# A fused graph-attention and expert kernel: a second place for the transposed queries, and the second block's queries computed in the first half pass

### Which function is being tuned?

```python
# x: (3327, 256) f32, adj: (3327, 3327) bool; padded to 26 tiles of 128 tokens
def gnn(neuron_states, adjacency, Wq, Wk, Wv):          # neuron_states = layernorm(x)
    q = neuron_states @ Wq.T
    k = neuron_states @ Wk.T
    v = neuron_states @ Wv.T
    mask = adjacency.T
    scores = jnp.where(mask, q @ k.T, -1e30)
    attn = jnp.where(mask, jax.nn.softmax(scores, axis=1), 0.0)
    return attn @ v
x = x + gnn(layernorm(x), adj, Wq, Wk, Wv)
x = x + ffn(layernorm(x), router_w, w1, b1, w2, b2)      # softmax router, top 2, gated, 64 slots of 256 tokens
```

### What does the change do?

`qT_hi` and `qT_lo` become twice as large, and the blocks of 512 queries alternate between the two places. The space comes from a smaller reserve for GpSimd's own DMA (`dynamic_dma_scratch_size=1024`); the kernel issues its DMAs from the SyncE queue. The second block's queries (block 1) are made in half pass 0, after steps 7 and 9, with their high parts on ScalarE in steps 8 and 10 and their low parts on VectorE in steps 9 and 11. The queries of block 2 and later stay where they were. The transposes of units 2 to 7 go to the banks of `attn_ps` in place of the `qr_ps` banks.

```diff
-        qT_hi = sb("qT_hi", [P, KC * Q], F32R)
-        qT_lo = sb("qT_lo", [P, KC * Q], F32R)
+        qT_hi = sb("qT_hi", [P, 2 * KC * Q], F32R)
+        qT_lo = sb("qT_lo", [P, 2 * KC * Q], F32R)
...
-        q_wide = [s[:].rearrange("p (k q) -> p k q", k=KC) for s in (qT_hi, qT_lo)]
+        def q_wide(blk):
+            at = blk % 2 * KC * Q
+            return [s[:, at:at + KC * Q].rearrange("p (k q) -> p k q", k=KC) for s in (qT_hi, qT_lo)]
...
         def prep_ps(u):
-            ps = route_ps if u % 2 == 0 else shift_ps[:] if u == 1 else q_ps
+            if u < 2:
+                ps = (route_ps, shift_ps[:])[u]
+            else:
+                ps = attn_ps[u % 2] if u < 8 else (route_ps, q_ps)[u % 2]
             return ps.rearrange("p (k b) -> p k b", k=KC)
...
         def query_out(blk, part):
-            return q_ps if part == 0 else max_ps[:] if blk == 0 else score_ps[0][:]
+            return q_ps if part == 0 else (max_ps[:], route_ps)[blk] if blk < 2 else score_ps[0][:]
...
# TensorE
-                if u == 3:
-                    pe.wait_ge(q_split, parts_of_queries(0))
+                if u in (8, 9):
+                    pe.wait_ge(q_split, parts_of_queries(1))
...
             def queries(b, part):
-                if part == 0:
-                    if b >= 3:
-                        pe.wait_ge(attn_taken, 2 * b - 2)
-                    else:
-                        pe.wait_ge(xnT_split, UNITS - 1)
+                if b == 1:
+
+                    pe.wait_ge(xnT_split, 4)
+                elif part == 0:
+                    pe.wait_ge(attn_taken, 2 * b - 2)
                 else:
                     pe.wait_ge(masked, UNITS * b + UNITS - 1)
                 query_part((b + 1) // 2, part)
...
-                if b % 2 == 1 and b < WIDE and u == 10:
+                if s in (7, 9):
+                    queries(1, s // 2 - 3)
+                if b % 2 == 1 and 3 <= b < WIDE and u == 10:
                     queries(b, 0)
-                if b % 2 == 1 and b < WIDE - 1 and u == 12:
+                if b % 2 == 1 and 3 <= b < WIDE - 1 and u == 12:
                     queries(b, 1)
...
# ScalarE
-                    act.wait_ge(scores_ready, 2 * UNITS * blk)
-                    dst, src = q_wide[0][:, part], ps
+                    at_least(act, scores_ready, 2 * UNITS * blk if blk > 1 else 0)
+                    dst, src = q_wide(blk)[0][:, part], ps
...
-                if u == 12 and b % 2 == 1 and b < WIDE:
+                if s in (8, 10):
+                    query_hi(1, s // 2 - 4)
+                if u == 12 and b % 2 == 1 and 3 <= b < WIDE:
                     query_hi((b + 1) // 2, 0)
...
# VectorE
+                if s in (9, 11):
+                    query_lo(1, s // 2 - 4)
                 if u == 12 and b % 2 == 1 and b < WIDE:
                     keep_max(s)
-                    query_lo((b + 1) // 2, 0)
-                    if b < WIDE - 1:
+                    if b >= 3:
+                        query_lo((b + 1) // 2, 0)
+                    if 3 <= b < WIDE - 1:
                         query_lo((b + 1) // 2, 1)
...
-    nc = _bacc.Bacc("TRN2", target_bir_lowering=False, num_devices=1)
+    nc = _bacc.Bacc("TRN2", target_bir_lowering=False, num_devices=1, dynamic_dma_scratch_size=1024)
```

More of the change, by code:

```diff
@@ L702, in scores @@
                             mm = split_product(score_ps[0][:, cols], (xnT_hi[:, k, 0:P], xnT_lo[:, k, 0:P]),
-                                               (q_wide[0][:, k, cols], q_wide[1][:, k, cols]), k == 0, k == KC - 1)
+                                               (q_wide(0)[0][:, k, cols], q_wide(0)[1][:, k, cols]), k == 0, k == KC - 1)
                     mm.then_inc(scores_ready, 1)
@@ L706, in scores @@
                 n = W // len(key_tiles(s))
-                parts = q_wide if b < WIDE else q_narrow[0]
+                parts = q_wide(b // 2) if b < WIDE else q_narrow[0]
                 for i, m in enumerate(key_tiles(s)):
@@ L964, in query_hi @@
                 if blk == 0:
-                    dst, src = q_wide[0][:, :, part * B:(part + 1) * B], ps.rearrange("p (k b) -> p k b", k=KC)
+                    dst, src = q_wide(0)[0][:, :, part * B:(part + 1) * B], ps.rearrange("p (k b) -> p k b", k=KC)
                 elif blk < WIDE // 2:
-                    act.wait_ge(scores_ready, 2 * UNITS * blk)
-                    dst, src = q_wide[0][:, part], ps
+                    at_least(act, scores_ready, 2 * UNITS * blk if blk > 1 else 0)
+                    dst, src = q_wide(blk)[0][:, part], ps
                 else:
@@ L1167, in query_lo @@
                     cols = slice(part * B, (part + 1) * B)
-                    lo(q_wide[1][:, :, cols], ps.rearrange("p (k b) -> p k b", k=KC), q_wide[0][:, :, cols]) \
+                    lo(q_wide(0)[1][:, :, cols], ps.rearrange("p (k b) -> p k b", k=KC), q_wide(0)[0][:, :, cols]) \
                         .then_inc(q_split, 1)
                 elif blk < WIDE // 2:
-                    lo(q_wide[1][:, part], ps, q_wide[0][:, part]).then_inc(q_split, 1)
+                    lo(q_wide(blk)[1][:, part], ps, q_wide(blk)[0][:, part]).then_inc(q_split, 1)
                 else:
```

### Where does the old version spend its time?

One profiled execution on the slowest core, in us unless ns is written; L12 is line 12 of the kernel. 1 busy time (PEld: TensorE's weight loads), 2 busy tenths in 40 slices (PEclk: granted clock), 3 DMA queues, 4 the chain that ended last, 5 costly groups with the idle time before them and its releaser, 6 DMA issues.

```text
span 709.2 us, 11439 instructions
## 1 busy us (share of the span) xinstructions
PE 695.5 (98%) x4062; PEld 604.1 (85%) x4062; DVE 507.6 (72%) x961; ACT 341.7 (48%) x636; POOL 342.4 (48%) x334
## 2 busy tenths in 40 slices
PE   6989999999999999999999999999999999999998
PEld 5668888888888888888888888888989999999998
DVE  6996676767677688777868887876888554474745
ACT  3666444444534353443534444343456945565562
POOL 3859475754837456662757457374665500000000
PEclk9999999999999999999999999999999999999999
DMA  8201101120111102011111201122032722222111
GB/s 267 40 24 34 53 19 45 34 78 30 32 44 64 60 20 74 25 54 44 35 61 33 90 19 30 46 68 86 16 112 96 268 91 88 77 90 76 61 45 46
DMA packets 32073, 45.70 MB, mean 64 GB/s; under 512 B 3984, under 2 KB 17040, under 8 KB 32016
## 3 DMA queue, kind: packets, MB, share of 16 engines
q1 hardware_dynamic: 32016, 44.97, 19.8%
HBM read 31.33 MB, written 13.63 MB: 63 GB/s over the span
## 4 chain that ended last, share of the span: by engine, by line
PE 91%; DVE 3%; issue 2%; POOL 2%; DMA 1%; ACT 0%; SPq 0%; DVEq 0%; POOLq 0%
PE attn_ps L637 14%; PE attn_ps L639 14%; PE attn_ps L638 14%; PE score_ps L637 12%; PE score_ps L639 12%; PE score_ps L638 12%; DVE ring L1185 1%; POOL pT_lo L574 1%; PE max_ps L637 1%; PE max_ps L639 1%; PE max_ps L638 1%; PE qr_ps L770 1%; PE qr_ps L772 1%; PE qr_ps L771 1%; PE shift_ps L637 1%
## 5 line engine op out<-in xcount | busy, mean ns | idle before, releaser
L574 POOL TENSOR_TENSOR pT_lo<-ring,pT_hi 128x512 fp32r<-128x512 f32 x163 | 211.6, 1304 | 199.7 <-ACT ring L996 199.6
L995 ACT ACTIVATE pT_hi<-ring 128x512 fp32r<-128x512 f32 x169 | 106.2, 628 | 239.9 <-DVE ring L1299 219.3
L1185 DVE SCALAR_TENSOR_TENSOR ring<-edges_sb,score_ps 128x512 f32<-128x512 uint8 x169 | 115.6, 684 | 108.9 <-PE score_ps L639 100.6
L637 PE MATMUL score_ps<-qT_hi,xnT_hi 128*128 128x512 f32 (+1 forms) x470 | 168.2, 358 | 1.8 <-DVE ring L1185 1.3
L639 PE MATMUL score_ps<-qT_hi,xnT_lo 128*128 128x512 f32 (+1 forms) x470 | 166.1, 353 | 0.0
L638 PE MATMUL score_ps<-qT_lo,xnT_hi 128*128 128x512 f32 (+1 forms) x470 | 165.5, 352 | 0.0
L637 PE MATMUL attn_ps<-pT_hi,xn_hi 128*128 128x512 f32 (+1 forms) x364 | 142.0, 390 | 1.6 <-POOL pT_lo L574 1.6
L639 PE MATMUL attn_ps<-pT_hi,xn_lo 128*128 128x512 f32 (+1 forms) x364 | 136.8, 376 | 0.0
L638 PE MATMUL attn_ps<-pT_lo,xn_hi 128*128 128x512 f32 (+1 forms) x364 | 136.7, 376 | 0.0
L996 ACT ACTIVATE ring<-ring 128x512 f32<-128x512 f32 x169 | 104.0, 616 | 0.0
L637 PEld LDWEIGHTS score_ps<-qT_hi,xnT_hi 128*128 128x128 f32 x470 | 88.3, 188 | 17.3 <-issue 4.5
(11 more groups left out here) (203 smaller groups left out, 1036.8 us busy)
## 6 DMA issues: line engine op xcount, KB each, us to landing
edges_sb<-in_edges SPq DMA_DIRECT2D x26, 256.0 KB, 2.7
xhatT_out<-r_sb SPq DMA_DIRECT2D x26, 256.0 KB, 2.4
edges_sb<-in_edges SPq DMA_DIRECT2D x13, 320.0 KB, 2.9
x<-in_x SPq DMA_DIRECT2D x13, 256.0 KB, 2.8
x_out<-x SPq DMA_DIRECT2D x13, 256.0 KB, 2.1
qT_hi<-xhatT_out SPq DMA_DIRECT2D x13, 256.0 KB, 2.7
qT_lo<-xhatT_out SPq DMA_DIRECT2D x13, 256.0 KB, 3.0
ring<-x_out SPq DMA_DIRECT2D x13, 256.0 KB, 5.1
```

The lines of the kernel that those rows point to most:

```text
L574: g.tensor_tensor(pT_lo[:, h % 3], slot(h), pT_hi[:, h % 3], ALU.subtract).then_inc(probs_split, 1)
L637: pe.matmul(out_ps, lhs[0], rhs[0], start=start, stop=False)
L995: a.activation(pT_hi[:, h % 3], slot(h), ACT.Exp, scale=1 / TINY).then_inc(exp_hi_out, 1)
L1185: v.scalar_tensor_tensor(out=slot(s), in0=edges_here, scalar=1.0, in1=score_ps[s % 2][:], op0=ALU.subtract, op1=ALU.add).then_inc(masked, 1)
```

### How fast was the old version?

| what | before |
|---|---|
| median of 3 runs | 710.57 us (710.53 to 711.29) |
| the profiled execution's own time | 711.04 us |
| its span in the trace | 709.2 us |
| granted TensorE clock | 1.00 throughout |
| TensorE matmul busy | 695.5 us (98%) |
| VectorE busy | 507.6 us (72%) |
| ScalarE busy, GpSimd busy | 341.7 us (48%), 342.4 us (48%) |
| chain that ended last | PE 91%, DVE 3%, issue 2%, POOL 2% |
| 20 to 30 us: PE, DVE busy of 10.00 us | 9.28, 9.83 |
| 40 to 50 us: PE, DVE busy of 10.00 us | 7.79, 9.78 |
| 70 to 80 us: PE, DVE busy of 10.00 us | 10.00, 5.59 |

### Faster or slower?

Run time stayed within half a per cent, down by 0.35%.

The change took 708.37 us (median of 7 runs, 707.79 to 708.75) against 710.57 us before (7 runs, 710.37 to 711.40): a ratio of 0.9965, with a 95% interval of 0.9955 to 0.9975 (the two medians alone give 0.9969, inside that interval). The profiled execution took 708.6 us, its span is 706.8 us, and the granted clock was 1.00.

The account below looks back on a forecast made before the run. Half pass 0 was taken as bound by VectorE, and TensorE as running without pause from about 50 us. 1.02 - 2.78 = -1.76 us, with little taken off for the narrow fit, gave 708.9 us, range 708.2 to 710.4 us.

Parts of the forecast that it names:

- The matmuls, 2.78 us: Half pass 1: taking out two parts of block 1's queries saves TensorE 1.39 us each, 2.78 us in all.
- No wait at the change of blocks: Step from block to block: nothing more is counted as gain, since no wait for queries stood there before.
- A low part costs 0.51 us between mask and maximum: VectorE, steps 9 and 11: mask to maximum grows from 0.71 to 1.22 us, 0.51 us per low part.
- The fit of TensorE's work into half pass 0: Half pass 0: the moved matmuls fit narrowly; step 10's scores ready at about 37.1 us, wanted at about 37.5 us.
- the 1.02 us of VectorE: Half pass 0, bound by VectorE: two added low parts at 0.51 us each lengthen the whole by 1.02 us.
- The sum: Whole kernel: VectorE's added 1.02 us less TensorE's removed 2.78 us gives -1.76 us.
- The way to a slower kernel that was named: Half pass 0: late transposes delay splits and masks, costing 2.78 plus 1.02 us, ending at 711.6 us; slower by over 0.2%: 0.07.

### Why the gain was larger than forecast

**The main cause.** Twelve matmuls of TensorE left a stretch in which TensorE runs without a pause, half pass 1, and went into half pass 0, where VectorE is the limit and TensorE had idle time. In the trace the stretch from the first values to the first scores of half pass 2 shrank from 32.19 to 29.28 us, by 2.91 us. Issuing the same twelve matmuls again in half pass 1, with all else of the change kept, brought that stretch back to 32.19 us and the time to 711.34 us against 708.37 us. The gain of these matmuls is larger than what VectorE pays for its added work in half pass 0, and that price came out at about half of what was forecast, as is told below. Putting the queries back to their old steps and keeping the second place, the new banks and the smaller reserve gave 710.74 us, ratio 0.9999.

**The matmuls, 2.78 us: right in kind, 0.13 us too low.** The forecast took 1.39 us for a part (six of the twelve matmuls) from the start of its first matmul to the start of the one behind it. The rest up to 2.91 us is in the pitch of the matmuls that stayed: in the 10 us from 70 us on, a matmul started 0.233 us behind the one ahead of it before the change, 0.229 us with it, and 0.233 us again where the twelve were issued again. So the slower pitch comes with them; why is not shown.

**No wait at the change of blocks: right.** It was said that nothing is to be won there, as no wait for queries stands there before. Repeating the matmuls alone brought back all of the 2.91 us, though the split of the queries on ScalarE and VectorE stayed away from the end of half pass 1.

**A low part costs 0.51 us between mask and maximum: right.** A low part is VectorE's subtraction that makes the low half of the split queries; two of them were moved into half pass 0. Mask to maximum took 1.19 us with one between, against 0.71 and 0.70 us, so it cost 0.48 us in step 9 and 0.49 us in step 11. That is less than its pitch of 0.61 us, because it runs in the time for which the maximum waits for the mask anyway. Where two low parts stood back to back, the second cost 0.60 us.

**The fit of TensorE's work into half pass 0: right, and as narrow as it was said.** VectorE's masks in steps 8 to 12 followed the operation ahead of them as closely as before the change (0.34 us, or 0.59 to 0.60 us). The scores of step 10 ended at 37.14 us and were masked at 37.55 us, where 37.1 and 37.5 were forecast. In the run with both low parts in step 11, where VectorE asked for the scores of step 10 earlier, it got them 0.2 us late.

**That the 1.02 us of VectorE reach the end in full: wrong.** This is the term of the sum that was mis-sized: 0.48 us reached it. The forecast treated half pass 0 as bound by VectorE alone up to the first values, since VectorE was busy 9.83 of 10 us. But a busy VectorE can be one that is blocked. The first `max_cols`, the small operation on 128x4 elements behind the first column maxima (`tile_max`), took 1.17 us before the change and ended with GpSimd's split of `xn` (44.62 and 44.59 us), which is GpSimd's making of the low half of the tokens (`xn_lo`). On that split, not on VectorE's work, hung the shift under the exponentials, the exponentials and the first values. GpSimd's chain begins with the last statistics of the tokens in step 10, and only one of the two low parts is ahead of them. So GpSimd was put back by 0.52 us and VectorE by 1.01 us, and VectorE's extra 0.5 us went into time that it had spent blocked: `max_cols` shrank to 0.68 us. With GpSimd's split held back until `max_cols` was done, `max_cols` took 0.17 us in either kernel, and the change then cost 0.94 us up to the first values. With both low parts ahead of the last statistics `max_cols` took 1.15 us and 0.51 us of the gain was gone in the trace (709.16 us). With both behind them the time was no better than the change's (708.40 us): VectorE was then the later of the two, and `max_cols` took 0.17 us.

The Trainium skill, page SBUF — State Buffer, section Who interferes with whom, says of VectorE and GpSimd: "Whoever issues first gets the shared pair for the whole instruction; the other fully blocks (not throttle)", and counts `tensor_scalar` among VectorE's operations that can take the shared pair. By that rule `max_cols`, a tensor_scalar from SBUF to SBUF begun during GpSimd's operation, is held until that operation is over; the traces agree: it ended 0.03 us behind it before the change and 0.04 us with it. The same section says that `tensor_reduce` never contends here: `tile_max` takes 0.69 us during GpSimd's two `xn_lo` (42.73 us before the change) and 0.68 us in a later half pass where GpSimd is idle (201.06 us), which agrees.

**The sum.** Forecast: 1.02 - 2.78 = -1.76 us. Shown by the trace: 0.48 - 2.91 = -2.43 us from the first mask to the first mask of half pass 2, and -2.47 us to the last mask. Of the 0.67 us between -1.76 and -2.43 us, 0.54 us are VectorE's term and 0.13 us TensorE's. The medians are 2.20 us apart and the ratio's interval spans 1.8 to 3.2 us, so this division rests on the traces. The way to a slower kernel that was named, transposes made late by the queries and with them the splits and the masks, did not occur, as the masks show.

### What carries over to other kernels?

Move work from the stretch where its engine is the limit to one where another engine is, and price both sides by pitches from the trace: the engine's next start, not the duration of the row. Before a stretch is called bound by a busy engine, look for a tiny operation with a long duration on its path; it may be blocked by a neighbour whose own chain then sets the time, and work added to the first engine behind the start of that chain can be free until that engine is again the later of the two. Here 0.48 of 0.94 us reached the end. An addition between two operations where the second waits for the first costs less than its own pitch.

### What did the runs show of the hardware?

- An operation of VectorE on 128x4 elements took 0.17 us alone and up to 1.17 us when it began during an operation of GpSimd on 128x510 elements; it ended with that operation. The profile shows this as busy time of VectorE, not as a wait. The kernel before has 13 such operations, one on 128x2 elements: the five that began while GpSimd was idle took 0.17 us each, the eight that began during one of its operations 0.43 to 1.17 us.
- It goes the other way too: held back behind `max_cols`, GpSimd's split began at 43.51 us, during VectorE's maximum of `ring` and `block_max` (two operands in SBUF, 43.34 to 44.04 us), and took 1.68 us in place of 1.29 us. The Trainium skill, page SBUF — State Buffer, section Who interferes with whom, states that a VectorE instruction with two SBUF inputs contends with a GpSimd instruction that reads SBUF; the 0.39 us here agree with it.
- A wait of VectorE for its own operation just in front costs it 0.10 to 0.13 us: the maximum starts 0.71 us behind the mask whose result it needs, while an operation of the same size that needs no such result starts 0.58 us behind the mask (34.84 to 35.42 us) or 0.61 us behind another (35.42 to 36.03 us).
